# Norms of the first 512 tokens moved into the attention's last periods, and the feed-forward part as two shifted chains

## The chip, the cores and the metric

The kernel runs on all 8 cores of one Trainium2 chip. Each core does the whole of its batch row (1024 tokens) up to the second attention, and a quarter of it (256 own tokens) after that; the cores exchange nothing. The metric is the device time of the slowest core in microseconds (us), the median of several executions. A core has five engines with a queue of their own: PE (TensorE, matmuls), DVE (VectorE), ACT (ScalarE), POOL (GpSimd) and SP (SyncE, which here only issues DMAs). Each engine takes its instructions strictly in the written order; between engines the kernel orders the work by semaphores, written by hand.

## The reference

```python
x = L0_attn_data                       # (2, 1024, 128)
x = x + LN(attention16(LN(x)))         # 16 heads of 64, softmax over 1024 keys
x = x + LN(ffn_moe(LN(x)))             # below
x = x + LN(linear_attention8(LN(x)))   # no softmax
x = x + LN(moe8_gelu(LN(x)))           # 8 experts, top 2
# ffn_moe(x):
s      = sigmoid(x @ enc_W + enc_b)            # 128 -> 256
cont   = s @ s2c_W + s2c_b                     # 256 -> 64
logits = tanh(cont @ rW1 + rb1) @ rW2 + rb2    # 64 -> 64 -> 8
gates  = top 2 of softmax(logits), normalised
h      = relu(cont @ We1[e] + be1[e])          # 8 experts, 64 -> 128
out    = sum_e gates[e] * (h @ We2[e] + be2[e])
m      = sigmoid(out @ c2s_W + c2s_b)          # 64 -> 256
return LN(sigmoid(m @ dec_W + dec_b)) * ln_g + ln_b
```

## The kernel before

`attention` works on 8 pairs of heads, and for each pair on 2 halves of 512 tokens. A half is 4 periods of two key tiles; so there are 64 periods, n = 0 to 63, eight to a pair. `places(n)` says what each period does beside its two score tiles: `first` and `second` are maxima for the next half, `early` and `late` are projections, rows of shifts, sums and outputs, which all use one PSUM bank called `misc`. In a period PE makes the scores of two key tiles (L387), ACT takes their exponential (L638), PE multiplies the two tiles of the period before with the values (L408), POOL adds the exponentials up over the keys (L1006), and DVE finds maxima (L787).

Six times in the attention SP loads a share of the 29 tensors of the later stages (`load_ffn_weights`, L1155); the last share is issued in pair 6, behind the inversion of half 11's sums. All loads count on one semaphore, `ffn_loaded`.

The last two halves (14 and 15, 512 tokens each) end in another way than the rest: `sum_tokens` (L431) sums the keys' totals as columns, `project_raw` (L454) projects the unnormalised heads, and DVE scales and adds them (L838, L854). With L854 the attention's output y is complete (`y_added` 3).

`behind_attention` starts there. Both halves of 512 tokens (index p = 0, 1) go through every stage one right behind the other: statistics of y, its root on ACT, residual, statistics of x, root, normalising; PE turns x (L1308); encode (L1330 to L1332), condense (L1340), route and gate (L1346 to L1353), eight expert hidden layers (L1362, L1363) whose relu ACT and DVE take, four pairs of expert outputs (L1383), the gates spread over rows (L1396), spread (L1404), decode (L1415, L1420). The choice of two experts (`pick_two`) is made once for all 1024 tokens. In the gaps PE runs matmuls that nobody reads (`keep_warm`, L88). The weights of this part are split into leading and remaining parts here, ACT making the leading parts (L1650 to L1653) and POOL the rest (L1286, L1288); the weights of the second attention are turned by PE (L1315, L1318). Then come the norms, the Gram matrix of the normalised tokens (L1429), the linear attention, and the experts of the own tokens (L1495 to L1507).

## Time and profile before

| | us |
|---|---|
| median of 3 runs | 495.84 (495.77 to 496.3) |
| profiled execution, its own time | 495.09 |
| span of its slowest core, core 5 | 493.3 |
| spans of the other seven cores | 487.8 to 490.3 |
| PE busy in the span of core 5 | 468.4 (95%) |
| POOL, DVE, ACT busy | 314.4, 281.0, 259.4 |
| last weighing of the attention (L408) ends, core 5 | 368.6 |
| first encode (L1330) starts, core 5 | 385.67 |
| last decode (L1420) ends, core 5 | 431.3 |
| Gram matrix (L1429) starts, core 5 | 445.65 |

The profile shows one execution. A line of a timeline gives the start and the length in us, the engine, the line of the kernel, what is written from what, and in brackets the idle time ahead of it and the instruction that ended it. PE's instructions overlap a little, so their lengths add up to more than the time between starts. A window's line gives the busy time of each engine in it and, after them, the granted clock of TensorE as a share of 2.4 GHz (1.00 is 2.4 GHz, 0.50 is 1.2 GHz).

### The profile page before, as it was taken

How to read it: one execution, taken by the hardware profiler on the slowest of the kernel's cores; microseconds unless marked ns; L12 is line 12 of the kernel's file. 1: busy time of each engine (PE TensorE's matmuls, PEld its weight loads, DVE VectorE, ACT ScalarE, POOL GpSimd, SP SyncE). 2: the span in 40 equal slices, each digit the busy share in tenths (PEclk: the TensorE clock that was granted, in tenths of full speed). 3: DMA queues.
4: the chain of work that ended last, by engine and by line, in shares of the span. 5: the costliest groups of instructions: out<-in, count | busy, mean ns of one | idle time of the engine just before them, and what ended most of it. 6: DMA issues, size and time to landing. Idle time of an engine off the chain costs nothing.

```text
span 493.3 us, 7325 instructions; the slowest of 8 cores (487.8 to 493.3 us)
## 1 busy us (share of the span) xinstructions
PE 468.4 (95%) x2720; PEld 248.1 (50%) x2720; DVE 281.0 (57%) x529; ACT 259.4 (53%) x393; POOL 314.4 (64%) x181
## 2 busy tenths in 40 slices
PE   4989999999999999999999999999999999968995
PEld 2554445444544544454444544545555454524795
DVE  5765555555566566656656565655258335594533
ACT  4764555555464555555565464554434664432554
POOL 4447687887979789797888888879943735000000
PEclk9999999999999999999999999999988979999999
DMA  4100000221010110105102000000004600000000
GB/s 114 35 13 0 2 19 15 53 9 34 2 43 2 33 28 5 33 2 81 26 9 35 2 22 18 19 22 2 22 2 146 196 0 1 2 0 1 1 1 13
DMA packets 30936, 13.07 MB, mean 27 GB/s; under 512 B 17450, under 2 KB 27828, under 8 KB 30900
## 3 DMA queue, kind: packets, MB, share of 16 engines
q1 hardware_dynamic: 30900, 12.60, 11.2%
q8 instruction: 22, 0.36, 0.3%
q14 instruction: 14, 0.11, 0.1%
HBM read 12.34 MB, written 0.19 MB: 25 GB/s over the span
## 4 chain that ended last, share of the span: by engine, by line
PE 88%; DVE 5%; ACT 4%; DMA 1%; POOL 1%; issue 1%; SPq 0%; DVEq 0%; POOLq 0%
PE pv L408 24%; PE scores L387 18%; PE mx L341 10%; PE misc L443 3%; PE misc L319 3%; PE D_half L88 2%; PE misc L418 2%; PE misc L321 2%; PE misc L320 2%; PE A_half L1507 1%; PE scores L393 1%; PE B_half L1507 1%; PE B_half L1383 1%; PE misc L314 1%; PE misc L360 1%; DVE stats_half L1024 1%
## 5 line engine op out<-in xcount | busy, mean ns | idle before, releaser
L1006 POOL TENSOR_TENSOR key_sum<-key_sum,probs 128x1024 f32<-128x1024 f32 (+1 forms) x96 | 222.7, 2319 | 27.9 <-ACT probs L638 17.8
L787 DVE TENSOR_REDUCE maxima<-mx 128x2 f32<-128x1024 f32 x120 | 147.0, 1225 | 116.6 <-PE mx L341 116.6
L638 ACT ACTIVATE probs<-scores 128x1024 f32<-128x1024 f32 x128 | 124.4, 1024 | 68.1 <-PE scores L387 55.8
L408 PE MATMUL pv<-probs,v 128*64 128x512 f32 x512 | 124.3, 607 | 0.0
L341 PE MATMUL mx<-ka,q_hi 64*128 64x512 f32 x248 | 63.7, 509 | 0.0
L408 PEld LDWEIGHTS pv<-probs,v 128*64 128x64 f32 x512 | 31.3, 137 | 54.9 <-issue 48.5
L387 PE MATMUL scores<-q_hi,kd_hi 64*128 64x512 f32 x256 | 54.1, 417 | 0.0
L387 PE MATMUL scores<-q_hi,kd_lo 64*128 64x512 f32 x256 | 50.9, 392 | 0.0
L387 PE MATMUL scores<-q_lo,kd_hi 64*128 64x512 f32 x256 | 50.7, 390 | 0.0
L341 PEld LDWEIGHTS mx<-ka,q_hi 64*128 64x128 f32 x248 | 23.5, 185 | 42.9 <-issue 22.5
L1006 POOL TENSOR_TENSOR key_sum<-probs 128x1024 f32<-128x1024 f32 (+1 forms) x16 | 37.0, 2315 | 5.4 <-ACT probs L638 5.4
L990 POOL TENSOR_TENSOR heads_out<-raw,inv_sum 128x512 f32<-128x512 f32 x14 | 17.9, 1279 | 30.4 <-DMA inv_sum<-inv_sums 30.4
L387 PEld LDWEIGHTS scores<-q_hi,kd_lo 64*128 64x128 f32 x256 | 24.3, 184 | 5.4
L387 PEld LDWEIGHTS scores<-q_lo,kd_hi 64*128 64x128 f32 x256 | 24.3, 185 | 5.1
L387 PEld LDWEIGHTS scores<-q_hi,kd_hi 64*128 64x128 f32 x256 | 24.4, 187 | 3.9 <-ACT probs L638 0.8
L661 ACT COPY row_sum<-misc 128x256 f32<-128x256 f32 x14 | 5.2, 374 | 37.8 <-PE misc L418 37.8
L658 ACT CAST shift<-misc 128x512 bf16<-128x512 f32 x16 | 9.4, 587 | 23.5 <-PE misc L360 23.5
L88 PE MATMUL C_half<-ident_bf 128*128 128x512 bf16 x66 | 16.3, 380 | 5.2 <-ACT rstd_half L1035 3.5
L644 ACT COPY raw<-pv 128x512 f32<-128x512 f32 x16 | 9.4, 588 | 18.2 <-PE pv L408 18.2
L319 PE MATMUL misc<-xT_hi,w_hi 128*128 128x512 f32 x32 | 16.2, 507 | 0.0
L443 PE MATMUL misc<-w_out,heads_out 128*128 128x128 f32 x112 | 16.2, 288 | 0.0
L443 PEld LDWEIGHTS misc<-w_out,heads_out 128*128 128x128 f32 x112 | 13.6, 191 | 3.6 <-issue 3.6
(342 smaller groups left out, 654.7 us busy)
## 6 DMA issues: line engine op xcount, KB each, us to landing
inv_sum<-inv_sums SPq DMA_DIRECT2D x28, 128.0 KB, 2.9
w_raw<-in_L_ffn_W_dram SPq DMA_DIRECT2D x8, 256.0 KB, 5.7
w<-in_L_ffn_W_dram SPq DMA_DIRECT2D x8, 256.0 KB, 7.2
w_raw<-in_L_attn_W_qkv_dram SPq DMA_DIRECT2D x8, 128.0 KB, 2.3
sum_cols<-row_sum SPq DMA_DIRECT2D x56, 1.0 KB, 1.7
x<-in_L_attn_data_dram SPq DMA_DIRECT2D x4, 128.0 KB, 3.1
probs<-in_L_attn_W_qkv_dram SPq DMA_DIRECT2D x2, 256.0 KB, 5.2
w_out<-in_L_attn_W_out_dram SPq DMA_DIRECT2D x1, 512.0 KB
```

What stands on the lines that cost most here:

```text
L88: nc.tensor.matmul(bank[:, 0:BANK], m.ident_bf[:, :], m.ident_bf[:, :].unsqueeze(1).broadcast_to([P, TILES, P]), start=True, stop=True)
L319: nc.tensor.matmul(out[:, :], w_hi[:, j, :], xT_hi[:, cols], start=True, stop=False)
L320: nc.tensor.matmul(out[:, :], w_lo[:, j, :], xT_hi[:, cols], start=False, stop=False)
L321: return nc.tensor.matmul(out[:, :], w_hi[:, j, :], xT_lo[:, cols], start=False, stop=True)
L341: last = nc.tensor.matmul(out[:, h, :], q_hi[st % 2][HALF[h], tok], ka[st % 2][HALF[h], C[kc]], start=True, stop=True)
L387: last = nc.tensor.matmul(out[:, h, :], keys[b][HALF[h], tok], queries[b][HALF[h], C[c]], start=restart and part == 0, stop=not restart an ...
L408: last = nc.tensor.matmul(pv[HALF[h], :], v[:, kt, cols], probs[:, u % RING, h, :], start=kt == 0, stop=kt == KEY_TILES - 1)
L443: last = nc.tensor.matmul(out[:, tok], heads_out[:, tok], w_out[:, half // 2, :], start=True, stop=True)
L638: nc.scalar.activation(probs[:, u % RING, :, :], scores[u % 2][:, :, :], ACT.Exp, scale=HD ** -0.5).then_inc(s["exp_done"], 1)
L787: nc.vector.tensor_reduce(maxima[:, i // 2, :, i % 2], mx[:, :, :], X, ALU.max).then_inc(s["mx_free"], 1)
L990: nc.gpsimd.tensor_tensor(heads_out[:, :], raw[:, :], inv_sum[:, :], ALU.mult).then_inc(s["normalised"], 1)
L1006: nc.gpsimd.tensor_tensor(key_sum[half % 2][:, heads, :], old, probs[:, u % RING, heads, :], ALU.add).then_inc(s["keys_added"], 1)
```

## The change

1. In the attention: ACT makes the leading parts of the feed-forward weights in periods 50 and 51 (pair 6), behind a wait for all 29 loads; POOL clears buffers at the start of half 2 and makes the remaining parts at the start of half 13; DVE reorders the small weights in period 57 and PE turns them in period 58.
2. The projection of half 14 moves from period 62 to period 61. Behind it DVE takes the statistics of y of the first 512 tokens, makes 1/sqrt by eight small instructions of its own (`inverse_root`), adds the residual, and later takes the statistics and the root of x and normalises, between its additions of the last keys. Of the last half POOL adds key tiles 1 to 5; DVE adds tiles 6 and 7 of both heads.
3. Behind the attention the two halves are two chains with gates of their own (`pick_best`, `pick_next`, `apply_weights`), the second one starting later; the PSUM banks are dealt out anew, and the instructions of PE, ACT, DVE and POOL are interleaved by hand. The norms behind decode are reordered so that the first half goes ahead.

The core of the diff:

```diff
-        early = [("q", st + 1, 0)] if nxt else []
+        early = [("q", st + 1, 0)] if nxt else [("turn_weights", 0)]
-        late = [("sum", 2 * st)] if nxt else [("token_sum", 2 * st)]
+        late = [("sum", 2 * st)] if nxt else [("token_sum", 2 * st), ("token_proj", 2 * st)]
-            second = [("token_proj", 2 * st)]
...
 # scalar, at the end of period n
+                if n == (LAST - 1) * PERIODS + 2:
+                    act.wait_ge(s["ffn_loaded"], 16 * FFN_LOADS)
+                    nc.scalar.copy(f.e1_hi[:, :, :], f.e1_raw[:, :, :])
+                elif n == (LAST - 1) * PERIODS + 3:
+                    nc.scalar.copy(f.enc_hi[:, :], f.enc_raw[:, :])
+                    nc.scalar.copy(f.r1_hi[:, :], f.r1_raw[:, :])
+                    nc.scalar.copy(f.dec_bias[:, :], f.dec_b[0:M0, :]).then_inc(s["w_hi"], 1)
+            nc.scalar.activation(m.b_qk[:, 0, 0:1], m.eps[:, 0:1], ACT.Sigmoid)
...
 # vector, last = n - 60
+                if n == LAST * PERIODS + 1:
+                    prepare_small()
+                if last == 1:
+                    dve.wait_ge(s["mx_free"], in_mx[("token_proj", NORMAL)] + 1)
+                    first_stats(first_y)
+                    first_root(1)
+                elif last == 2:
+                    add_last_keys(4)
+                    add_last_keys(5)
+                    first_residual()
+                elif last == 3:
+                    add_last_keys(6)
+                    add_last_keys(7)
+            first_stats(first_x)
+            first_root(2)
             invert_tokens(HALVES - 1)
+            first_normal()
             add_tokens(("token_proj", HALVES - 1))
...
 # gpsimd
+                if half == 2:
+                    clear_buffers()
+                elif half == HALVES - 3:
+                    rest_ffn_weights()
-                for kt in range(1, KEY_TILES):
+                for kt in range(1, POOL_KEYS + 1 if half == HALVES - 1 else KEY_TILES):
...
+def inverse_root(nc, ch, w, tiles):
+    var, scaled, square, z = (a[:, 0:tiles] for a in (w.mv[:, :, 1], w.scaled_var, w.square, w.rstd))
+    ch.link(nc.vector.tensor_scalar(scaled, var, EPS, ROOT_SCALE, ALU.add, ALU.mult))
+    ch.link(nc.vector.tensor_scalar(z.bitcast(I32), scaled.bitcast(I32), -0.5, ROOT_SEED, ALU.mult, ALU.add))
+    for step in ROOT_STEPS:
+        ch.link(nc.vector.tensor_tensor(square, z, z, ALU.mult))
+        ch.link(nc.vector.tensor_tensor(square, square, scaled, ALU.mult))
+        ch.link(nc.vector.scalar_tensor_tensor(out=z, in0=square, scalar=step, in1=z, op0=ALU.subtract, op1=ALU.mult))
...
 # tensor, behind the attention
-            prepare_weights()
-            keep_warm(nc, m, D[0], 9)
-            pe.wait_ge(s["residual"], 1)
-            keep_warm(nc, m, D[0], 13)
             turn_x(0)
-            turn_x(1)
-            for stage in (encode, condense):
-                for p in R2:
-                    stage(p)
+            pe.wait_ge(s["last_inverted"], 2)
+            keep_warm(nc, m, D[1], 6)
+            encode(0)
+            condense(0)
+            keep_warm(nc, m, D[1], 9)
+            pe.wait_ge(s["cont_lo"], 1)
+            expert_hidden(0, 0)
...
+            expert_out(0, 3)
+            encode(1)
+            turn_gates(0)
+            condense(1)
...
 # vector, behind the attention
-            for p in R2:
-                y_stats(p)
+            split_x(0)
+            norms[1].stats(n[1], y1)
+            norms[1].own_root(n[1], TILES)
+            residual(1, y1, 0)
+            x_stats(1)
+            condense(0)
+            norms[1].own_root(n[1], TILES)
```

On ACT, in pair 6, around periods 50 and 51, stood (the scores' exponentials are `probs`, `q_hi` and `kd_hi` the queries and keys of the next pair, `shift` the row of maxima of half 13):

```order
L638 ACTIVATE probs<-scores0 128x1024 [waits keys_added,weighed,scores_ready]
L638 ACTIVATE probs<-scores1 128x1024 [waits keys_added,weighed,scores_ready]
L599 ACTIVATE q_hi1<-misc,b_qk 128x512 [waits misc_full]
L638 ACTIVATE probs<-scores0 128x1024 [waits keys_added,weighed,scores_ready]
L638 ACTIVATE probs<-scores1 128x1024 [waits keys_added,weighed,scores_ready]
L607 ACTIVATE kd_hi1<-misc,b_qk 128x256 [waits misc_full]
L608 CAST kd_hi1<-misc 128x256
L658 CAST shift<-misc 128x512 [waits misc_full]
L638 ACTIVATE probs<-scores0 128x1024 [waits keys_added,weighed,scores_ready]
```

and stands now:

```order
L650 ACTIVATE probs<-scores0 128x1024 [waits keys_added,weighed,scores_ready]
L650 ACTIVATE probs<-scores1 128x1024 [waits keys_added,weighed,scores_ready]
L611 ACTIVATE q_hi1<-misc,b_qk 128x512 [waits misc_full]
L730 CAST e1_hi<-e1_raw 128x1024 [waits ffn_loaded]
L650 ACTIVATE probs<-scores0 128x1024 [waits keys_added,weighed,scores_ready]
L650 ACTIVATE probs<-scores1 128x1024 [waits keys_added,weighed,scores_ready]
L619 ACTIVATE kd_hi1<-misc,b_qk 128x256 [waits misc_full]
L620 CAST kd_hi1<-misc 128x256
L674 CAST shift<-misc 128x512 [waits misc_full]
L732 CAST enc_hi<-enc_raw 128x256
L733 CAST r1_hi<-r1_raw 128x64
L734 CAST dec_bias<-dec_b 64x128
```

The copy of the expert weights now stands between the two pairs of exponentials, with the wait for all loads, and three smaller ones behind the copy of the shift row; nothing is taken away there.

On DVE at the end of the attention stood, from the additions of key tiles 2 and 3 on (`key_sum1` is the sum over the last half's keys, `y` the attention's output, `inv_tok` the inverted sums):

```order
L892 TENSOR_TENSOR key_sum1<-key_sum1,probs 128x512 [waits last_keys,exp_done] x2
L838 SCALAR_TENSOR_TENSOR y<-mx,inv_tok,y 128x128 [waits misc_free,mx_full]
L838 SCALAR_TENSOR_TENSOR y<-mx,inv_tok,y 128x128 x3
L838 SCALAR_TENSOR_TENSOR y<-mx,inv_tok,y 128x128 [waits y_added]
L838 SCALAR_TENSOR_TENSOR y<-mx,inv_tok,y 128x128 x3
L892 TENSOR_TENSOR key_sum1<-key_sum1,probs 128x512 [waits last_keys,exp_done] x4
L819 RECIPROCAL inv_tok<-misc 128x8 [waits misc_full]
L838 SCALAR_TENSOR_TENSOR y<-mx,inv_tok,y 128x128 [waits misc_free,mx_full,last_inverted]
L838 SCALAR_TENSOR_TENSOR y<-mx,inv_tok,y 128x128 x3
L854 TENSOR_TENSOR y<-y,heads_out 128x512 [waits last_scaled,y_added]
L1024 BN_STATS stats_half0<-y 128x6 [waits y_added]
L1024 BN_STATS stats_half0<-y 128x6 x3
```

and stands now, from the middle of the first root on:

```order
L1145 SCALAR_TENSOR_TENSOR rstd_half0<-square0,rstd_half0 128x4 [waits data_dve]
L1143 TENSOR_TENSOR square0<-rstd_half0 128x4 [waits data_dve]
L1144 TENSOR_TENSOR square0<-square0,scaled_var0 128x4 [waits data_dve]
L1145 SCALAR_TENSOR_TENSOR rstd_half0<-square0,rstd_half0 128x4 [waits data_dve]
L917 TENSOR_TENSOR key_sum1<-key_sum1,probs 128x512 [waits last_keys,exp_done,data_dve]
L917 TENSOR_TENSOR key_sum1<-key_sum1,probs 128x512 [waits last_keys,exp_done]
L1152 SCALAR_TENSOR_TENSOR x<-y,rstd_half0,x 128x128 x4
L1160 SCALAR_TENSOR_TENSOR own_shift<-mv0,rstd_half0 128x2
L917 TENSOR_TENSOR key_sum1<-key_sum1,probs 128x1024 [waits keys_added,last_keys,exp_done,residual]
L917 TENSOR_TENSOR key_sum1<-key_sum1,probs 128x1024 [waits last_keys,exp_done]
L1129 BN_STATS stats_half0<-x 128x6 x4
L1132 BN_AGGR mv0<-stats_half0 128x2 [waits data_dve]
```

The additions of tiles 4 and 5 have moved behind the root of the first 512 tokens, those of tiles 6 and 7 behind their residual and become twice as wide, and the statistics of x follow them ahead of the inverted sums.

On PE behind the last weighing (`misc` the sums of the last half's keys, `mx` its projection) stood:

```order
L431 MATMUL misc<-ones,key_sum1 128x1 [waits misc_free,last_keys,keys_added]
L431 MATMUL misc<-ones,key_sum1 128x1 x7
L454 MATMUL mx<-w_out,raw 128x128 [waits mx_free,raw_ready]
L454 MATMUL mx<-w_out,raw 128x128 x7
L88 MATMUL pv<-ident_bf 128x512 x6
L1315 MATMUL D_half1<-ident,qkv_raw 128x128 [waits last_inverted,ffn_loaded]
L1315 MATMUL D_half1<-ident,qkv_raw 128x128 x2
L88 MATMUL D_half0<-ident_bf 128x512 x7
L1318 MATMUL D_half1<-ident,wo_ordered 128x128 [waits wo_ordered]
L88 MATMUL D_half0<-ident_bf 128x512 x9
L88 MATMUL D_half0<-ident_bf 128x512 [waits residual]
L88 MATMUL D_half0<-ident_bf 128x512 x12
```

and stands now:

```order
L437 MATMUL misc<-ones,key_sum1 128x1 [waits misc_free,last_keys]
L437 MATMUL misc<-ones,key_sum1 128x1 x7
L460 MATMUL mx<-w_out,raw 128x128 [waits mx_free,raw_ready]
L460 MATMUL mx<-w_out,raw 128x128 x7
L1463 MATMUL A_half0<-ident,xn_half0 128x128 [waits xn_vector]
L1463 MATMUL A_half0<-ident,xn_half0 128x128 x3
L92 MATMUL D_half1<-ident_bf 128x512 [waits last_inverted]
L92 MATMUL D_half1<-ident_bf 128x512 x5
L1478 MATMUL B_half0<-xT_hi_half0,enc_hi 128x512 [waits split,xT_lo]
```

The sums no longer wait for POOL's part, the turning of the weights is gone from here, and of the matmuls that nobody reads six are left ahead of the first encode.

## Rows read from the trace of the kernel before

**Rows 1.** Span and granted clock of three cores.

```profile
core 2: 488.1 us, clock 0.995
...
core 5: 493.3 us, clock 0.985
...
core 7: 489.8 us, clock 0.994
```

**Rows 2.** Windows of core 5: PE, PEld, DVE, ACT, POOL busy, then clock, DMA.

```profile
358.00:360.00 2.00, 2.00 (x20) 1.74 (x18) 1.27 (x2) 1.53 (x2) 0.43 (x1) 0.69 0.03 8
...
372.00:374.00 2.00, 2.00 (x8) 0.87 (x7) 1.72 (x5) 1.82 (x5) 0.00 (x0) 0.60 0.01 4
...
398.00:400.00 2.00, 2.00 (x6) 1.52 (x6) 1.73 (x8) 1.38 (x2) 0.00 (x0) 0.50 0.00 0
```

**Rows 3.** DMA issues of core 5's SP queue: start, length, line, transfer.

```profile
304.43 0.33 SPq L255 DMA_DIRECT2D inv_sums<-inv_cols  x1
...
307.02 0.58 SPq L1155 DMA_DIRECT2D r_raw<-in_L_ffn_rW_dram  x1
...
308.77 0.43 SPq L1155 DMA_DIRECT2D q_b<-in_L_attn_b_qkv_dram  x1
```

**Rows 4.** Windows of core 5 where the last load lands.

```profile
310.50:310.75 0.25, 0.25 (x2) 0.21 (x3) 0.22 (x1) 0.25 (x1) 0.25 (x1) 1.00 0.35 55
...
310.75:311.00 0.25, 0.25 (x3) 0.18 (x1) 0.25 (x1) 0.25 (x1) 0.25 (x1) 1.00 0.04 0
```

**Rows 5.** Timeline of core 5's ACT: start us, length us, work, idle ahead.

```profile
300.77 0.69 ACT L599 ACTIVATE q_hi<-misc,b_qk 128x512 fp32r<-128x512 f32 x1
...
303.77 1.94 ACT L638 ACTIVATE probs<-scores 128x1024 f32<-128x1024 f32 x2 [2.31 <-PE scores L387]
...
378.36 1.05 ACT L1653 CAST e_hi<-e_raw 128x1024 fp32r<-128x1024 f32 x1
```

**Rows 6.** Timeline of core 5's PE beside them.

```profile
305.68 1.94 PE L408 MATMUL pv<-probs,v 128*64 128x512 f32 x8
...
307.55 0.40 PE L360 MATMUL misc<-ident_bf,neg_max 128*128 128x128 bf16 x4
```

**Rows 7.** Windows with an idle PE: core 7's end, core 5's start.

```profile
488.00:489.80 1.80, 0.00 (x0) 0.00 (x0) 0.00 (x0) 0.00 (x0) 0.00 (x0) 0.50 0.21 73
...
4.00:8.00 4.00, 1.31 (x4) 0.58 (x4) 3.79 (x22) 1.40 (x6) 0.73 (x1) 1.00 0.52 149
```

**Rows 8.** Timeline of core 2's PE, last keys to Gram.

```profile
366.99 1.95 PE L431 MATMUL misc<-ones,key_sum 128*128 128x1 f32 x16 [0.37 <-POOL key_sum L1006]
...
383.63 0.50 PE L1330 MATMUL B_half<-xT_hi_half,enc_hi 128*128 128x512 f32 x1 [0.53 <-DVE xT_lo_half L1755]
...
424.03 2.05 PE L1420 MATMUL A_half<-dec,spikes_half 128*128 128x128 f32 x16
...
440.47 2.02 PE L1429 MATMUL B_half<-xn_half 128*128 128x129 f32 x16 [0.85 <-ACT xn_half L1063]
```

**Rows 9.** Window of core 2 that holds most of the feed-forward part.

```profile
394.00:432.00 38.00, 35.16 (x154) 17.62 (x155) 22.05 (x70) 20.68 (x37) 11.21 (x11) 1.00 0.00 1
```

**Rows 10.** Timeline of core 2's DVE at the end of the attention.

```profile
359.63 2.29 DVE L838 SCALAR_TENSOR_TENSOR y<-mx,inv_tok,y 128x128 f32<-128x128 f32 x8 [0.68 <-PE mx L454]
...
361.83 2.30 DVE L892 TENSOR_TENSOR key_sum<-key_sum,probs 128x512 f32<-128x512 f32 x3
...
371.38 0.69 DVE L854 TENSOR_TENSOR y<-y,heads_out 128x512 f32<-128x512 f32 x1
```

**Rows 11.** Timeline of core 5's DVE in the norms.

```profile
374.14 0.87 DVE L1024 BATCH_NORM_STATS2 stats_half<-y 128x6 f32<-128x128 f32 x4
...
375.05 0.38 DVE L1027 BATCH_NORM_AGGREGATE mv<-stats_half 128x2 f32<-128x6 f32 x4
...
376.87 1.14 DVE L1735 SCALAR_TENSOR_TENSOR x<-y,rstd_half,x 128x128 f32<-128x128 f32 x4
...
382.06 0.16 DVE L1047 SCALAR_TENSOR_TENSOR shift<-mv,rstd_half 128x4 f32<-128x4 f32 x1
```

More of the change, by code:

```diff
@@ L1046, in factors, with shifts @@
         self.inverse(w, tiles)
+        self.shifts(w, tiles)
+    def shifts(self, w, tiles):
         self.nc.vector.scalar_tensor_tensor(
@@ L1303, in gpsimd @@
                                         ).then_inc(s["mixed"], 1)
+            pool.wait_ge(s["gates"], 2)
+            for e in range(EXPERTS // 2, EXPERTS):
+                split_w1(e)
         def tensor(pe):
@@ L1594, in scalar @@
             norms = [Norms(nc, act, s, p, m.eps) for p in R2]
+            norms[0].done, norms[1].done = 3, 2
             def apply_half(p, src, out):
@@ L1847, in vector @@
+            norms[1].apply(n[1], list_of(half(m.x, 1)), list_of(xn[1]), VECTOR_TILES).then_inc(s["xn_vector"], 1)
+            relu(0, 2)
+            relu(0, 4)
+            pick(0)
+            split_x(1)
+            relu(0, 6)
+            dve.wait_ge(s["gap"], 1)
+            pick_next(nc, ch, g0[0], rank)
+            make_gates(0)
             split_gates(0)
             weigh(0, 0)
-            split_gates(1)
-            for k in range(1, PAIRS0):
-                relu(1, 2 * k - 1)
-                weigh(0, k)
@@ L1853, in vector @@
-            relu(1, EXPERTS - 1)
-            for k in range(PAIRS0):
-                weigh(1, k)
+            condense(1)
+            weigh(0, 1)
+            weigh(0, 2)
+            relu(1, 1)
+            weigh(0, 3)
+            pick(1)
+            relu(1, 4)
+            pick_next(nc, ch, g0[1], rank)
+            make_gates(1)
+            split_gates(1)
+            weigh(1, 0)
+            weigh(1, 1)
+            add_second(1)
+            weigh(1, 2)
+            add_second(2)
+            weigh(1, 3)
@@ L1864, in vector @@
             again_stats(1)
-            for stage in (add_ffn, x_stats, x_apply):
-                for p in R2:
-                    stage(p)
+            norms[1].inverse(n[1], TILES)
+            residual(1, list_of(post[1]), 1)
+            x_stats(1)
+            x_apply(0)
+            norms[1].factors(n[1], TILES)
+            x_apply(1)
             dve.wait_ge(s["gram_sum"], 2)
```

604 lines of the change are left out of this document (333 added, 271 removed).

## The prediction

> **What bounds the kernel now.** I read the spans of the cores first. Core 5 is the slowest, 493.3 us, against 488.1 us on core 2, with the same program; only the granted clock differs [rows 1]. In the windows core 5 has stretches at 0.5 of full speed while PE is 100% busy, near 360, 372 and 400 us [rows 2]; in the one near 372 only idle matmuls ran; core 7 has one such stretch in the feed-forward part and ends 1.7 us behind core 2. So a low stretch on the path costs about 1.7 us, and the long one on core 5 the rest of its 5.2, about 3.4. I work out the change on core 2, which has none on its path, and add them back at the end.
>
> Up to 367 us PE is busy without a gap: between the last weighing with values of one period and the next thing in its queue nothing is idle [rows 6]. A microsecond lost by PE there is lost for good. Behind it come a chain of norms on DVE and ACT from the last sums at 366.99 to the first encode at 383.63, then the feed-forward part to the last decode, 424.03 + 1.9 = 425.9, then norms again until the Gram matrix at 440.47 [rows 8], ending near 442.4. In 38 us of the feed-forward part PE is busy for 35.16, so it is bound by PE [rows 9].
>
> **The change, first part: ACT's new wait in pair 6.** In period 50 ACT ends with the copy of q, 300.77 + 0.69 = 301.46, and its next exponentials start at 303.77 [rows 5]. The new instruction between them waits for all 29 loads. The last four are issued by SP from 307.02 to 308.77 + 0.43 = 309.2, behind the inversion of half 11 at 304.43 [rows 3], which itself needs DVE's work of period 51. The change leaves this queue alone, and nothing in front of it depends on the exponentials that are now late. The DMA engines still move 55 GB/s up to 310.75 and nothing after [rows 4]. So the wait ends at about 310.9; the cast takes 1.05 [rows 5], of which about 0.95 passes before the next instruction can start: the exponentials start at 311.85, not 303.77, 8.1 us late.
>
> Who waits for them: PE can still do the scores, the second maximum, the key projection and the weighing of period 51, to 305.68 + 1.87 = 307.55. Next in its queue is the shift row of half 13 [rows 6], which needs `misc`, which needs DVE's remainder of the keys, which needs ACT's copy of them, which stands behind the late exponentials. Before, that chain was done at about 307.4. So PE is released at 307.4 + 8.1 = 315.5 and loses 315.5 − 307.55 = **8.0 us** (7.5 to 8.5). POOL only gets ahead by it. The three further casts behind the shift row take about 0.7 us in a gap of 0.8 us: nothing.
>
> **The clock after it.** PE then has stood still for 8 us. After core 7's last matmul the granted clock falls to 0.50 within the last 5 us of the span, but between 4 and 8 us on core 5 PE is busy for only 1.31 of 4 us, after having done nothing at all, and the clock reads 1.00 [rows 7]. By the first row PE comes back at 1.2 GHz, and a low stretch in the bound part costs 1.7 to 3.4; by the second it costs nothing. I take **2.5**, bounds 0 and 3.4, since the first row follows a busy PE as here. The Trainium skill (TensorE: Matmul & The Clock Gate, "What's actually happening") says that half speed is the default and that activity releases it; by it the start of the span would read 0.50, which it does not, and the 2.5 would stand without doubt.
>
> **The rest of the attention.** Turning four weight blocks on PE in period 58 adds **0.5** us (a norm's 128x128 blocks are turned at this rate behind the attention; 0.4 to 0.9). POOL's 3.7 us in half 2 and 3.4 us in half 13 (what the same instructions take behind the attention now) are hidden: it is busy for 314.4 of 493.3 us, waits for the inverted sums in each half, and the sums that need it come a period later. DVE's 1.1 us in period 57 lie in gaps of more than that. If these covers were gone, each would cost 1 to 2 us.
>
> **The end of the attention.** On core 2, the projection of half 14 now ends at about 358.2 instead of 359.6. DVE then has: adding the two heads 2.29, to 360.5; statistics 0.87 + 0.38 [rows 10, 11], to 361.8; the root. Its eight instructions are as small as the 0.16 at the end of [rows 11], about 0.2 from start to start with the wait: 1.6, to 363.4. Tiles 4 and 5 at 0.72 each (2.30 for three) [rows 10], to 364.85; residual 1.14 + 0.16, to 366.1; tiles 6 and 7, twice as wide, 1.3 each (twice the narrow one's 0.69, less what starting a second one costs), to 368.75. The sums start then, 1.8 us later than 366.99. Behind them on DVE: statistics 1.25, root 1.6, inversion 0.2, to 371.9; four normalisings 1.15, to 373.05; adding 1.13 and 0.69, to 374.9 (y was complete at 371.38 + 0.69 = 372.07); the remainder of the turned x 0.7, to 375.6. The first encode starts at 375.65 instead of 383.63: **−8.0** (−6.5 to −8.5). What is gone from the path is the second half's norms and ACT's roots; what is late next is DVE's queue.
>
> **The feed-forward part.** Before, 425.9 − 383.6 = 42.3 us with some 38 of PE work. Now PE has only the first half at first: encode 1.4, condense 1.7, then it waits, since DVE splits `cont` only behind the second half's statistics, root, residual and statistics: 375.6 + 1.25 + 1.6 + 1.15 + 1.25 + 0.75 = 381.7. That is 6.1 us for 3.1 of work. The rest of the matmuls, 35.3 us, follow with two places where I see a gap: 1.3 us where the second condense waits for spikes and copies behind each other on ACT, and 0.2 for the last decode. 6.1 + 35.3 + 1.5 = 42.9: **+0.6** (−3 if ACT and DVE never hold PE up and the gates come early, +3 if they do as in the first 6 us once more).
>
> **The norms behind.** The first half's work can start 4 us before the last decode ends, but DVE has all of it: from the first decoded half to the second half's last factors I count 17 to 18 us of DVE instructions, two to three more than its queue before has left at that point, as the own root adds 1.6 and nothing is dropped. Against 16.4 us from decode to the end of the Gram matrix I get 16.2: **−0.2** (−1.5 to +1). Behind it nothing changes.
>
> **The sum.** 8.0 + 2.5 + 0.5 − 8.0 + 0.6 − 0.2 = +3.4 on core 2. Low stretches: the slowest core had 5.2 us of them; I keep that (3.5 to 6.5). Against the profiled execution's 495.09 that gives 498.5; the median of the runs stands 0.75 above that execution, so I forecast **499.0**.
>
> **The rivals.**
> - *The wait in pair 6 costs nothing.* If all loads had landed by 301.5, the 8.0 and 2.5 fall away: 499.0 − 10.5 = 488.5, faster. It decides at 9.4 us before the 310.9 that I read. Against it stands that SP issues the last load at 308.77 [rows 3]; for it, only that I may have the period wrong by some. It is the case on the other side. 0.12.
> - *The chains save more.* The lower end of the feed-forward term, −3, and of the norms, −1.5: 499.0 − 5 = 494, faster. For it speaks that the two halves no longer wait for one choice of gates; against it that PE is busy for 35.16 of 38 us already [rows 9]. 0.14.
> - *The clock stays high after the stand-still*, as in the first us of the span [rows 7]: 496.4, no change by what can be told. 0.13.
> - *A low stretch at the head of the chain.* From the last weighing to the first encode PE has 9 us with sums on single columns, small blocks and six idle matmuls. Before, the sums and the projection alone were followed by the low stretch near 372 on core 5 [rows 2], which cost nothing. Now it would lie on encode, condense and turning: +1.4 to +3.4, 501.5. 0.16.
> - *The forecast*, 497 to 501: 0.45.
>
> **How the numbers follow.** A measurement of this kernel tells 0.2%, 1.0 us. Faster than 494.85: 0.12 + 0.14 = 0.26. Within: 0.13. Slower than 496.83: 0.45 + 0.16 = 0.61. The range leaves out the first rival and a little above: 492.5 to 503. As both signs are held by cases, the likeliest one's own range is 496.9 to 501.5.
>
> **What would show it.** In the new trace ACT's cast of the expert weights starts at 310 to 311 us, with 9 us of idle time ahead of it that a DMA ends, and PE shows a gap of 8 us ahead of the shift row of half 13, then windows at a clock of 0.5 to 0.8. The last weighing ends near 377 to 378 on a core without another low stretch, the sums start 2 us behind it, the first encode 9 us behind it, the last decode 43 us behind the first encode. I am wrong if ACT has no gap at period 50, if PE finds other work during it, or if the feed-forward part takes less than 40 us.

## The result, and the profile after

The changed kernel is slower: 509.57 us median (506.73 to 509.9, 4 runs) against 495.8 for the kernel before, a ratio of 1.0278 (95% interval 1.0250 to 1.0306), 13.8 us. The forecast was 499.0 with a range of 492.5 to 503: the sign was right, the size was not. Executions in which the cores of one die or of both ran at a lower clock throughout are left out of the medians and ratios below, and the numbers of runs are those of the runs kept.

All eight cores are slower, and they have moved apart. Spans of the changed kernel's cores (us, and mean granted clock of TensorE), beside [rows 1]:

```profile
core 3: 497.7 us, clock 0.976
...
core 5: 497.2 us, clock 0.976
core 6: 507.5 us, clock 0.958
core 7: 499.9 us, clock 0.976
```

Where the time goes is seen at five places of PE's queue: the end of the last weighing of the attention, the start of the last sums, the first encode, the end of the last decode, and the start of the Gram matrix. I read them from PE's timeline in the one profiled execution of each kernel, for the core that the forecast was worked out on, for the slowest core, and for their counterparts after (core 3 has no low clock between 393 and 446 us, core 6 is the slowest):

| us | before, core 2 | after, core 3 | before, core 5 | after, core 6 |
|---|---|---|---|---|
| last weighing ends | 366.6 | 380.0 | 368.6 | 383.6 |
| last sums start | 367.0 | 382.8 | 369.0 | 386.4 |
| first encode | 383.6 | 390.1 | 385.7 | 395.0 |
| last decode ends | 426.1 | 436.8 | 431.2 | 445.1 |
| Gram starts | 440.5 | 449.7 | 445.7 | 459.0 |
| span | 488.1 | 497.7 | 493.3 | 507.5 |

The stretches between them, from the same numbers (last weighing to first encode 17.0, 10.1, 17.0, 11.4; first encode to last decode 42.5, 46.7, 45.6, 50.0) say that the attention ends 13.4 to 15.0 us later, that the head of the feed-forward part is 5.6 to 6.9 us shorter, and that the feed-forward part itself is 4.3 to 4.5 us longer.

**The stand-still in pair 6.** ACT's and PE's timelines of core 6 (start us, length us, work, idle time ahead and what ended it), answering to [rows 5, 6]:

```profile
300.73 0.69 ACT L611 ACTIVATE q_hi<-misc,b_qk 128x512 fp32r<-128x512 f32 x1
312.16 1.04 ACT L730 CAST e_hi<-e_raw 128x1024 fp32r<-128x1024 f32 x1 [10.74 <-DMA q_b<-in_L_attn_b_qkv_dram]
313.11 1.93 ACT L650 ACTIVATE probs<-scores 128x1024 f32<-128x1024 f32 x2
```

```profile
305.64 1.94 PE L413 MATMUL pv<-probs,v 128*64 128x512 f32 x8
316.67 0.58 PE L365 MATMUL misc<-ident_bf,neg_max 128*128 128x128 bf16 x4 [9.09 <-DVE kd_lo L828]
```

It is the chain that the prediction named: ACT stands until the last load has landed, PE runs out of work at 307.6 and waits for the remainder of the keys. The gap is 7.97 to 9.09 us on the eight cores, half of them above 8.5. The clock behind it, in windows of core 3 (from:to, then the stretch, busy us of PE, PEld, DVE, ACT and POOL, granted clock, DMA):

```profile
309.00:310.00 1.00, 0.00 (x0) 0.00 (x0) 0.00 (x0) 0.00 (x0) 0.00 (x0) 1.00 0.57 117
310.00:311.00 1.00, 0.00 (x0) 0.00 (x0) 0.00 (x0) 0.00 (x0) 0.00 (x0) 0.61 0.21 39
...
319.00:320.00 1.00, 1.00 (x8) 0.81 (x8) 0.05 (x1) 0.44 (x1) 1.00 (x2) 0.50 0.00 0
320.00:321.00 1.00, 1.00 (x8) 0.28 (x6) 0.00 (x0) 0.61 (x2) 1.00 (x3) 0.77 0.00 0
321.00:322.00 1.00, 1.00 (x7) 0.50 (x5) 0.79 (x1) 1.00 (x1) 1.00 (x1) 1.00 0.00 0
```

PE comes back at 316.5 and works at 0.50, which is 1.2 GHz, until about 320.5: some 2.1 us of full-speed work lost.

**A second gap, which the prediction did not have.** In period 57 PE waits for DVE's maxima. DVE's timeline on core 6, then GpSimd's (POOL's), then PE:

```profile
347.39 0.68 DVE L854 TENSOR_TENSOR y<-misc,y 128x512 f32<-128x512 f32 x1
347.99 2.41 DVE L923 COPY wo_ordered<-wo 128x128 f32<-128x128 f32 x1
350.43 2.49 DVE L925 TENSOR_TENSOR dec_bias<-dec_b,dec_bias 1x128 fp32r<-1x128 f32 x1
352.99 0.12 DVE L928 MEMSET rank<- 128x1 f32 x8
353.12 0.38 DVE L929 TENSOR_REDUCE same_head<-ident 128x8 f32<-128x128 f32 x1
353.42 1.21 DVE L809 TENSOR_REDUCE maxima<-mx 128x2 f32<-128x1024 f32 x1
```

```profile
345.38 2.38 POOL L1119 TENSOR_TENSOR key_sum<-probs 128x1024 f32<-128x1024 f32 x1
347.90 4.88 POOL L1119 TENSOR_TENSOR key_sum<-key_sum,probs 128x1024 f32<-128x1024 f32 x2
```

```profile
354.69 0.50 PE L346 MATMUL mx<-ka,q_hi 64*128 64x512 f32 x2 [3.14 <-DVE maxima L809]
```

A copy of 128x128 takes 2.41 us and a subtraction in a single partition 2.49 us. POOL's two additions run from 347.90 to 352.78; DVE's two operations end where they end. On cores 5 and 7, where the copy falls into a pause of POOL, the same copy takes 0.26. The copy and the subtraction are blocked until POOL's instruction has ended. The maxima, the sum into `y` and the reduction of `same_head` have one operand in SBUF or none, and are not held: 0.38 us for `same_head` beside POOL's third addition. But one operand alone does not decide it, since the copy has only one too. The Trainium skill (SBUF — State Buffer, "Who interferes with whom") says just that: a VectorE instruction with two inputs in SBUF, or a copy in a two-port mode, and a GpSimd instruction that reads SBUF exclude each other for the whole instruction. The trace agrees on the subtraction, with 2.49 us for 128 elements; the copy is held as well, and whether it ran in such a mode no view shows. PE's gap is 0.85 to 1.57 us on six cores, where only the subtraction is held for long, and 3.14 and 3.15 us on cores 6 and 4, where both are; there the clock drops once more (355 to 359 us on core 6).

**The end of the attention.** DVE, POOL and PE of core 3, answering to [rows 10, 8]:

```profile
375.24 0.89 DVE L1140 TENSOR_SCALAR scaled_var<-mv 128x4 f32<-128x4 f32 x1
376.17 0.17 DVE L1141 TENSOR_SCALAR rstd_half<-scaled_var 128x4 int32<-128x4 int32 x1
...
380.20 2.55 DVE L917 TENSOR_TENSOR key_sum<-key_sum,probs 128x1024 f32<-128x1024 f32 x2
```

```profile
373.40 2.71 POOL L1119 TENSOR_TENSOR key_sum<-key_sum,probs 128x512 f32<-128x512 f32 x2 [1.71 <-ACT probs L650]
```

```profile
382.80 1.95 PE L437 MATMUL misc<-ones,key_sum 128*128 128x1 f32 x16 [2.83 <-DVE key_sum L917]
...
387.89 2.77 PE L92 MATMUL D_half<-ident_bf 128*128 128x512 bf16 x6
390.09 0.99 PE L1478 MATMUL B_half<-xT_hi_half,enc_hi 128*128 128x512 f32 x1
```

The sums start 2.8 us behind the last weighing, where they started 0.4 behind it. The first instruction of the root takes 0.89 instead of 0.17 us and ends at 376.13, where POOL's additions end at 376.11: it is held too, with one operand in SBUF. DVE works without a pause from there to the last keys, so these 0.7 us are in the 2.8.

**The feed-forward part.** PE's busy time in it, core 2 before, then core 3 after (up to the first expert, and from there to the last decode):

```profile
383.63:426.08 42.45, 40.69 (x171) 1.00 0.12 30
```

```profile
390.09:396.35 6.26, 6.26 (x22) 0.84 0.96 276
396.35:436.81 40.46, 38.29 (x167) 1.00 0.23 60
```

### The profile page after: what moved, and what is told of

Same layout as the page of the kernel before. It is cut to its first block, busy times and chain, and to the rows that moved or that the text cites. A ratio compares the mean times of both kernels' runs of the same rounds, so it can differ in the third digit from the quotient of the medians.

```text
span 507.5 us, 7298 instructions; the slowest of 8 cores (497.2 to 507.5 us)
## 1 busy us (share of the span) xinstructions
PE 470.6 (93%) x2689; PEld 251.5 (50%) x2689; DVE 298.4 (59%) x582; ACT 255.1 (50%) x387; POOL 311.9 (61%) x179
## 4 chain that ended last, share of the span: by engine, by line
PE 83%; DVE 8%; ACT 4%; DMA 2%; issue 1%; SPq 1%; DVEq 0%; ACTq 0%
PE pv L413 22%; PE scores L392 17%; PE mx L346 10%; PE misc L449 3%; PE misc L324 3%; PE D_half L1528 2%; PE scores L398 1%; PE misc L423 1%; PE A_half L1651 1%; PE misc L326 1%; PE misc L325 1%; PE B_half L1651 1%; DVE stats_half L1129 1%; PE misc L319 1%; PE misc L437 1%
## 5 line engine op out<-in xcount | busy, mean ns | idle before, releaser
L1119 POOL TENSOR_TENSOR key_sum<-key_sum,probs 128x1024 f32<-128x1024 f32 (+1 forms) x94 | 219.9, 2339 | 38.8 <-ACT probs L650 29.8
L413 PEld LDWEIGHTS pv<-probs,v 128*64 128x64 f32 x512 | 31.4, 137 | 55.4 <-issue 48.3
L392 PE MATMUL scores<-q_hi,kd_lo 64*128 64x512 f32 x256 | 51.3, 394 | 0.0
L92 PE MATMUL C_half<-ident_bf 128*128 128x512 bf16 x66 | 17.6, 410 | 4.3 <-ACT rstd_half L1187 4.2
L449 PEld LDWEIGHTS misc<-w_out,heads_out 128*128 128x128 f32 x112 | 13.5, 191 | 3.6 <-issue 3.6
```

The lines of the kernel that those rows point to most:

```text
L92: nc.tensor.matmul(bank[:, 0:BANK], m.ident_bf[:, :], m.ident_bf[:, :].unsqueeze(1).broadcast_to([P, TILES, P]), start=True, stop=True)
L392: last = nc.tensor.matmul(out[:, h, :], keys[b][HALF[h], tok], queries[b][HALF[h], C[c]], start=restart and part == 0, stop=not restart an ...
L413: last = nc.tensor.matmul(pv[HALF[h], :], v[:, kt, cols], probs[:, u % RING, h, :], start=kt == 0, stop=kt == KEY_TILES - 1)
L449: last = nc.tensor.matmul(out[:, tok], heads_out[:, tok], w_out[:, half // 2, :], start=True, stop=True)
L1119: nc.gpsimd.tensor_tensor(key_sum[half % 2][:, heads, :], old, probs[:, u % RING, heads, :], ALU.add).then_inc(s["keys_added"], 1)
```

## The experiments

**e1_loads: the wait alone taken away.**

```
-                if 1 <= st < LAST:
-                    load_ffn_weights(sp, m, s, st - 1, LAST - 1)
+                if 1 <= st < LAST - 1:
+                    load_ffn_weights(sp, m, s, st - 1, LAST - 2)
```

> The changed kernel with one edit: the 29 feed-forward loads are issued over five pairs instead of six, so that the last one has landed a whole pair (about 42 us) before ScalarE's casts in period 50 ask for it. No instruction on TensorE, VectorE, ScalarE or GpSimd moves. Theory (the wait for the loads costs its gap and the half clock behind it): the 9.1 us gap ahead of 316.67 us and the granted clock of 0.50 up to 321.5 us both go, 9.1 + 2.4 = 11.5 us, so 509.6 - 11.5 = 498.1 us (range 496.5 to 499.5), and ScalarE's cast shows no idle time ended by a DMA. Rival (the casts themselves, 1.05 us and their followers, are too long for the place): a gap of 1 to 3 us stays in period 50 and the time is 500 to 503 us. Rival (the stall only shifted work that is late anyway at the end of the attention): over 503 us.

495.36 us median (492.62 to 498.34, 10 runs), 14.2 less than the changed kernel and 0.9967 of the kernel before (0.9941 to 0.9994), which stood at 496.8 beside these runs and at 495.8 beside the changed kernel. ACT's cast follows its predecessor at once (302.24 behind the copy of q at 301.66 + 0.69, core 1); the gap and the low clock behind it are gone on all cores. More went than the 11.5 expected, and the time lies below the expected range. By the five places, the slowest core (507.5, now 491.9) wins 13.5 us to the last weighing, because no core is held twice in period 57 any more (gaps 1.16 to 1.50 on all eight), and 3.6 us in the feed-forward part of the traced execution, which takes 46.4 to 46.7 us on all eight cores where four of the changed kernel's took 49.9 to 50.0. The casts cost nothing that can be seen. Behind the Gram's start it loses 2.8 us again (51.4 instead of 48.6), to a lower clock that the last section shows. In the middle of the cores the last weighing ends at 369.0 us, 11.1 earlier than in the changed kernel and 2.1 later than before.

**e4_stall: the wait alone put into the kernel before.**

```
+                if n == (LAST - 1) * PERIODS + 2:
+                    act.wait_ge(s["ffn_loaded"], 16 * FFN_LOADS)
```

> The kernel before with one line added: ScalarE waits in period 50 for all 29 feed-forward loads, at the place where the changed kernel does, and uses nothing of them there; no work is moved. Theory (the wait alone, without any cast behind it, costs the time in which the 43 ns-to-2 us queue of loads on SyncE has still to land): a PE gap of 7 to 8 us that ends at about 315 us, half clock for 5 us behind it (2.4 us), and 495.8 + 10.0 = 506 us (504.5 to 507.5): the casts that the changed kernel has behind the wait are then worth the last 1.1 us of its 9.1 us gap. Rival (the casts, not the wait, make the gap): under 499 us.

505.76 us median (505.56 to 508.25, 4 runs), 1.0189 of the kernel before (1.0151 to 1.0226): +9.4 us for one line that waits and does nothing, as expected. Core 2:

```profile
312.37 1.94 ACT L638 ACTIVATE probs<-scores 128x1024 f32<-128x1024 f32 x2 [10.40 <-DMA q_b<-in_L_attn_b_qkv_dram]
...
315.93 0.58 PE L360 MATMUL misc<-ident_bf,neg_max 128*128 128x128 bf16 x4 [7.79 <-DVE kd_lo L808]
```

The gap is 6.98 to 7.79 us without the casts, and 7.97 to 9.09 with them: the cast of 1.04 us ahead of the exponentials is the difference, as expected. The last weighing ends at 376.6 us in the middle of the cores, 9.7 later than before. The 9.4 us of the whole time are not as clean: from the Gram's start to the end cores 4 to 7 take 51.0 to 51.2 us, where cores 0 to 3, and all cores of the kernel before, take 47.6 to 47.7; the last section comes to that. So the end of the attention is the better measure: of the 13.1 us by which it is late in the middle of the cores, the wait and what it sets off are 9.7 (put in alone) to 11.1 (taken out alone).

**e2_small and e3_both: DVE's two blocked operations moved to POOL.**

```
             def rest_ffn_weights():
                 pool.wait_ge(s["w_hi"], 1)
+                nc.gpsimd.tensor_copy(f.wo_ordered[...], f.wo[...]).then_inc(s["wo_ordered"], 1)
+                pool.wait_ge(s["wo_ordered"], 1)
+                nc.gpsimd.tensor_tensor(f.dec_bias[REST_ROW, :], ..., ALU.subtract).then_inc(s["dec_bias"], 1)
+                pool.wait_ge(s["dec_bias"], 1)
```

with the two instructions taken out of `prepare_small`; e3_both has the edit of e1_loads too.

> The changed kernel with one edit: the copy into wo_ordered and the subtraction for dec_bias (1x128) are done by GpSimd at the start of half 13's key sums, beside the other rests, instead of by VectorE in period 57. VectorE keeps the eight memsets and the reduction of same_head there. Theory (these two VectorE operations, with both operands in SBUF, are held until the 2.4 us addition that GpSimd is running has ended): the PE gap of 0.85 to 3.15 us that ends at 351 to 355 us goes on all eight cores, VectorE's row of maxima follows within 0.6 us of its matmuls, and the slowest cores (4 and 6, blocked twice) win 3.1 us and up to 1.6 us of low clock: about 505 us (503.5 to 506.5), the 9 us stall in period 50 staying as it is. Rival (VectorE is simply full in period 57, whatever GpSimd does: its two operations' own work is only 0.3 us): the gap stays and the time stays at 509 us or more. Rival (GpSimd has no room in half 13 for 0.9 us more): a new gap ahead of the key sums of 1 us, 506 to 508 us.

> Both edits of the two runs ahead of it (loads over five pairs; the two small operations on GpSimd). Theory (the two costs are separate and add): 498.1 less the 1.5 to 4.7 us of the second gap, 494.5 us (493 to 496.5), with the last weighing of the attention ending at 366.5 to 368 us as before, the sums 2.5 to 2.8 us behind it and the first encode at 377 to 379 us. What is left against 495.8 is then the head that is some 6 us shorter less a feed-forward part that is 4 to 7.5 us longer. Rival (the costs overlap): as e1_loads within 1 us.

In both, no core has a gap in period 57 of 0.8 us or more, so the operations and not a full DVE made it; POOL has room for them. The times of e2_small, 515.8 to 517.8 us in six runs, say nothing of the edit: in each of them two to six cores have a mean clock of 0.92, in the profiled one cores 4 to 7. Cores 0 to 3 end the last weighing at 377.9 to 378.7 us there, against 378.8 to 380.1 on the same cores of the changed kernel. e3_both: 494.5 us median (492.46 to 497.48, 8 runs), ratio 0.9967 (0.9938 to 0.9997). The last weighing ends at 367.1 to 368.9 us, 367.9 in the middle of the cores against 369.0 in e1_loads. The second gap by itself is worth about 1 us where cores are held once; its 3.1 us on two cores are gone in e1_loads already, so they came from where the stall had put POOL and DVE against each other. That e3_both is faster than e1_loads was expected, by 3.6 us; the medians, 494.5 and 495.4, and the equal ratios do not show it.

**e5_warm: ten warming matmuls ahead of the last sums, on e3_both.**

```
+            keep_warm(nc, m, scores[0][:, 0, :], 10)
             sum_tokens(HALVES - 1)
```

> e3_both with one edit: ten warming matmuls (128x512 bf16, 0.23 us each at full clock, into a bank of the scores that is free by then) between the last weighing of the attention and its sums, where TensorE stands still 2.82 us for VectorE's last keys. Theory (that stand-still is what drops the granted clock to 0.50 over some 7 us of the head, where e3_both has 3.4 us of lost clock on most cores): the clock stays at 1.00 there, the 32 matmuls of sums and raw projection take 1.95 + 1.2 us again instead of up to 3.6 + 2.1, the first encode comes 1.3 us earlier than the 7.3 to 8.4 us behind the sums that e3_both shows, and the time is 1 to 2 us under e3_both's, 494.8 us (493.5 to 496.0). Rival (the first encode hangs on VectorE alone, which is busy without a gap from the keys to the first normalised tile): clock full, first encode and time unchanged within 0.4 us. Rival (the drop comes later instead, in the single-chain part of the feed-forward): sum of lost clock and time unchanged.

493.06 us median (492.53 to 493.61, 5 runs), where 494.8 was expected; of the kernel before only two runs stand beside it, 492.84 and 493.59, so the ratio is 0.9999 (0.9977 to 1.0020): no gain over the kernel before is shown, and e3_both was not run beside it. In the trace the low clock at the head halves on seven cores (372 to 380 us in e3_both, 373 to 377 here) and the first encode comes 6.8 to 7.3 us behind the sums, against 6.8 to 8.4 in e3_both: 0.8 us in the median of the cores, where I expected 1.3. Five of the eight cores fall to 0.50 near 405 us, so the rival of a drop that comes later holds for some.

**e6_pool: the last two keys divided between POOL and DVE again.** `POOL_KEYS` is 7 instead of 5, on e3_both, and the sums wait for POOL's additions again.

> e3_both with one edit: the last half's key sums 6 and 7 are divided between GpSimd and VectorE again as in the kernel before (GpSimd one head, VectorE the other, 128x512 each), instead of whole on VectorE (128x1024, 2.55 us for the two). Theory (VectorE is the bound from the weighing's end to the first encode, so each us taken off it comes off the end): VectorE saves about 1.1 us, of which the lock gives some back, the sums start 1.3 to 2.0 us behind the last weighing instead of 2.82, the first encode 0.8 us earlier, 495.6 us (494.5 to 496.5). Rival (VectorE's operations with two SBUF inputs are held for GpSimd's 1.3 to 1.7 us additions, now two more of them beside the residual and the keys): nothing gained or 0.5 to 1 us lost, sums 2.8 us or more behind the weighing.

The theory lost, the rival won: the sums start 3.8 us behind the last weighing on six cores, not 1.3 to 2.0, and later than with the wide additions on DVE. The one time, 493.81, is too few for a ratio. The reason stands in DVE's and POOL's timelines of core 0:

```profile
364.34 0.16 DVE L1146 SCALAR_TENSOR_TENSOR rstd_half<-square,rstd_half 128x4 f32<-128x4 f32 x1
364.54 1.18 DVE L1144 TENSOR_TENSOR square<-rstd_half 128x4 f32<-128x4 f32 x1
365.75 0.16 DVE L1145 TENSOR_TENSOR square<-square,scaled_var 128x4 f32<-128x4 f32 x1
365.95 1.18 DVE L1146 SCALAR_TENSOR_TENSOR rstd_half<-square,rstd_half 128x4 f32<-128x4 f32 x1
```

```profile
364.42 2.68 POOL L1120 TENSOR_TENSOR key_sum<-key_sum,probs 128x512 f32<-128x512 f32 x2 [0.74 <-ACT probs L649]
```

Operations on four columns, 0.16 us each, last 1.18 when one of POOL's two additions is running. DVE's additions of tiles 6 and 7 are 1.1 us shorter than in e3_both, its two held operations 2.0 us longer, and DVE ends 1.0 us later: moving work from DVE to POOL lengthened DVE's own list.

**e7_nofill: the 15 warming matmuls at the head of the feed-forward part taken out.**

> e3_both with one edit: the 15 warming matmuls at the head of the feed-forward (6 ahead of the first encode, 9 behind the first condense) are left out. Theory (they stand in time in which the single first chain waits for ScalarE and VectorE anyway; the feed-forward part is 4 us longer than before because of those waits and not because of the fillers): from the first encode to the last decode it stays 46.0 to 46.7 us at full clock, with 2 to 3 us more idle TensorE; the clock may fall there on more cores, at 1.7 to 3.4 us each, so the time is 496.4 us + 0 to 3 (495.5 to 500). Rival (the fillers themselves hold back the encode and the first expert): the part falls to 44 to 45 us and the time to 494.5 us or less.

On core 7, which has low clock only at its head, the part takes 47.06 us with PE busy for 43.33 of them; core 4 of e3_both, with the fillers, takes 46.44 with 43.85. So they stand in waiting time: the part does not shrink. On five other cores it takes 51.5 to 52.9 us, with longer stretches at 0.50. 495.39 us median (3 runs); ratio 1.0044 (1.0015 to 1.0074), to only two runs of the kernel before.

**e8_poolwarm** (e6_pool with six warming matmuls ahead of the sums):

> e6_pool with six warming matmuls ahead of the sums. Theory: both gains, 494 us (492.8 to 495.5). Rival: no better than the better one of e5_warm and e6_pool.

495.38 us median (3 runs), inside the expected range, but no better than e5_warm's 493.06: the rival. Its trace has seven cores at 485.3 to 487.0 us, the shortest group seen, and core 7 at 493.8. Core 7 alone fell to 0.50 at 404 to 412, 421 to 426 and 442 to 449 us.

**e9_condense, e10_tail: warming matmuls at the two other pauses**, on e5_warm.

```
             turn_gates(0)
+            keep_warm(nc, m, C[0], 4)
             condense(1)
...
-            keep_warm(nc, m, C[0], 16)
+            keep_warm(nc, m, C[0], 26)        (e10_tail only)
```

> e5_warm with one edit: four warming matmuls (0.85 us at full clock) into a free bank ahead of the second chain's condense, where TensorE stands still 0.92 us for ScalarE's expert_outs and spikes. Theory (that pause and the 64-column products behind it are what comes ahead of the fall of the clock at 401 to 411 us that half of the cores of e5_warm show, and that makes their part from first encode to last decode 49.5 to 50.0 instead of 46.4 us): no core falls there, all eight take 46.3 to 46.7 us for the part, the slowest core ends at 487 to 488 instead of 491 us and the time is 490.5 us (489.5 to 492.5). Rival (which cores fall has nothing to do with the 0.92 us): three to five cores still show a stretch at 0.50 near 405 us and the time stays at 493 us. Rival (the fillers delay the condense): the part 46.8 to 47.5 us on every core.

> e9_condense with one edit: ten more warming matmuls behind the last decode (26 instead of 16), where TensorE stands still 2.5 to 3.5 us for ScalarE's square roots. Theory (this pause drops the clock at 434 to 446 us and makes the Gram products 3.8 instead of 2.0 us on some cores): the drop goes, 0 to 1.5 us off the slowest core, 0.5 us in the median: 490 us (489 to 492). Rival (the Gram waits for VectorE's normalised tiles whatever the clock): unchanged within 0.4 us. Rival (ten are too many): the part between last decode and Gram grows above 12.9 us.

e9_condense fills its pause and the clock falls all the same, on seven of eight cores. Core 0, PE's timeline and a window:

```profile
394.56 1.03 PE L92 MATMUL C_half<-ident_bf 128*128 128x512 bf16 x4
395.64 1.93 PE L1491 MATMUL D_half<-spikes_half,s2c 128*64 128x512 f32 x4
```

```profile
402.00:404.00 2.00, 2.00 (x9) 1.72 (x8) 1.34 (x2) 0.23 (x1) 1.44 (x2) 0.50 0.00 0
```

My theory on the 0.92 us pause is false, and the rival (three to five cores fall, 493 us) nearer. Core 6, which did not fall, takes 46.4 us for the part, six of the others 49.6 to 50.1 and core 0 51.2. e10_tail is alike in the feed-forward part. The last stretch of low clock, between 435 and 445 us, which four cores of e9_condense have, is gone on all cores, and from the Gram to the end all take 48.3 us, where cores 1, 3 and 6 of e9_condense took 48.9, 49.0 and 50.0. The time from last decode to Gram is 13.7 to 13.9 us on all cores. Six cores of e9_condense had 13.8 to 13.9 there too, but core 6, whose feed-forward part takes 46.4 and here 47.0 us, had 12.8 and has 13.7: there that much filling delays the Gram by 0.9 us, and takes from the gain in clock. The times are 492.94 us median for e9_condense (8 runs), ratio 0.9962 (0.9944 to 0.9981), and 492.4 for e10_tail (6 runs), ratio 0.9953 (0.9928 to 0.9978). Both missed their expected 490.5 and 490. They lie 0.4 and 0.5% below the kernel before; by the medians, against 494.0 of its 9 runs, that is 1.0 and 1.6 us. Mended, the change is at most a small gain.

## Where the prediction was wrong, and where it was right

Three steps of the prediction failed. "The slowest core had 5.2 us of them; I keep that": it is 9.8. "6.1 + 35.3 + 1.5 = 42.9" for the feed-forward part: it is 46.7, with 38.3 us of matmuls in place of the 35.3. "DVE's 1.1 us in period 57 lie in gaps of more than that": PE has a gap of 0.85 to 3.15 us there. The new wait, the largest term, was right in mechanism, and in size within 0.5 us in the middle of the cores.

The prediction's own terms, measured core 2 before against core 3 after, and then the spread:

| term | forecast | measured | miss |
|---|---|---|---|
| last weighing: stall, clock, turning weights | +11.0 | +13.4 | +2.4 |
| last weighing to first encode | −8.0 | −6.9 | +1.1 |
| first encode to last decode | +0.6 | +4.3 | +3.7 |
| last decode to Gram and the rest | −0.2 | −1.1 | −0.9 |
| slowest core above that core | 5.2 | 9.8 | +4.6 |

The misses sum to 10.9 of the 11.1 us between the forecast for the profiled execution, 498.5, and its 509.6. All but one lie on the same side, so hardly anything cancelled.

*The wait of ACT in period 50: right in place, chain and nearly in size.* Forecast 8.0, measured 8.5 in the middle of the cores. The wait ended at 310.8 to 312.5 us, forecast 310.9. The first rival, that all loads had landed by then, is dead: in e4_stall the wait alone makes a gap of 7.0 to 7.8 us.

*The clock behind it: right.* 2.5 forecast, about 2.1 by the windows. The rival of a clock that stays high falls with them: the clock of a PE that stood still fell to 0.50 and was still there when work came back. What spoke for this rival was the 1.00 of [rows 7] beside an idle PE at the start of the span, and that row was misread. The clock column shows 1.00 there, but the matmuls do not run at it (core 5 of the kernel before):

```profile
9.89 0.63 PE L320 MATMUL misc<-xT_hi,w_lo 128*128 128x512 f32 x1
...
19.64 0.39 PE L320 MATMUL misc<-xT_hi,w_lo 128*128 128x512 f32 x1
```

```profile
8.00:10.00 2.00, 1.55 (x5) 1.27 (x6) 1.87 (x5) 1.31 (x4) 1.41 (x2) 1.00 0.24 91
```

The same matmul takes 0.63 us at 9.9 and 0.39 at 19.6 us, and 0.63 is what a 128x512 matmul of L1479 takes at a shown clock of 0.50 (core 3 after, 390.88). So PE ran at half speed at the start, and the row is no case of a full clock beside an idle PE.

*"DVE's 1.1 us in period 57 lie in gaps of more than that": wrong.* I took the operations at their own length. Beside POOL they last as long as POOL's instruction, 4.9 us for the two on core 6 and 3.4 on core 3. A wait of DVE's on POOL was in none of the rivals, though the additions of 2.4 us run in nearly all of the last pairs. On core 3 the gap of 1.57 us is most of the 2.4 missed at the last weighing; the first gap, 8.6 instead of 8.0, is another part. On the slowest core it is 3.14. e3_both, without the two operations, ends the last weighing 1.0 us before e1_loads.

*The end of the attention: the mechanism right, 1.1 us too good.* The sums start 2.8 us behind the weighing, forecast 2.1: DVE's list was right but for the 0.7 us for which POOL held the first instruction of the root, the same lock as in period 57. From there to the first encode it is 7.3 us, forecast 6.9, and 8.0 to 8.6 on the seven other cores, because behind the new pause of PE the sums, the projection or the six idle matmuls run at 0.50: the six take 2.77 us on core 3 after and 1.66 on core 4 of e3_both, where the stretch is 6.8. That was the rival "a low stretch at the head of the chain", which came true beside the forecast and not in place of it.

*The feed-forward part: the sum was mis-sized.* I wrote "some 38 of PE work" between first encode and last decode and subtracted from it. The window from 383.63 to 426.08, which stands in none of the prediction's rows, shows 40.69 busy. Up to the first expert my 6.1 us is 6.26. The rest was to be 35.3 of matmuls and 1.5 of gaps: it is 38.29 and 2.2. So my term held 3.0 us too little work. As to why the part is longer than before: without the nine fillers (2.3 us), the second half's turning, which stood ahead of the encode before (0.6), and what the clock of 0.84 in the first 6.26 us took (1.0), 40.6 us of the 44.55 are left; before it is 40.5 (40.69 less 0.2 of a filler). The work is the same. Fillers and idle time grew from 1.9 to 4.5 us, and the rest is the turning and the low clock. e7_nofill shows that the fillers fill waits. That these waits come from one chain alone waiting for ACT and DVE, at its head and at its end, rests on this accounting and is not shown; an order with both halves in step behind norms of the changed kind was not tried.

*The norms behind:* −0.2 forecast. It is −1.6 to the Gram's start and +0.4 behind it on core 3; on the cores with low clock in the feed-forward part it is −0.5 to the Gram's start.

*The spread: wrong.* I kept the 5.2 us of the kernel before. Core 6 stands 9.8 above core 3: 3.6 up to the last weighing (held twice, with low clock behind it), 1.3 at the head, 3.3 in the feed-forward part, 1.1 and 0.5 behind it. The clock was low behind each of the three new pauses of PE, in period 50, in period 57 on cores 4 and 6, and ahead of the sums, and on some cores also where there was no pause (last section); the time is that of the worst core.

What I asked the trace for came out so: cast at 310 to 311 with 9 us idle (310.8 to 312.5 with 9.6 to 10.7), PE gap of 8 us (8.0 to 9.1), clock 0.5 to 0.8 (0.50), last weighing at 377 to 378 (378.7 to 380.1 on six cores, 384 on two), sums 2 us behind (2.8), first encode 9 us behind (10.1 to 11.5), last decode 43 us behind (46.4 to 50.0). None came clearly early.

## What to carry to other kernels

A wait for loads belongs a whole stage behind their issue: one line put the end of the attention 9.7 us later here, because the last of 29 loads was issued at 308.8, 7 us after ACT had come to the wait, and with the loads issued a pair earlier the gap was gone. Count a small VectorE operation at the length of the GpSimd instruction that it may meet, if it reads two operands from SBUF, copies inside SBUF or is a scalar operation inside SBUF like that on `scaled_var` (0.89 instead of 0.17 us), and look for a place where GpSimd rests. Take the busy time of the very stretch that a term is about, not of a smaller one beside it. Where a clock column and the length of a known matmul disagree, go by the matmul.

## What the runs showed of the hardware

*A third level of the granted clock.* In the dense expert matmuls at the end all eight cores of the kernel before are at 1.00; in e1_loads all eight are at 0.81, and in e3_both four are (cores 0, 1, 6 and 7). e1_loads' core 1, then e3_both's cores 1 and 3, the same window of 10 us:

```profile
468.00:478.00 10.00, 10.00 (x77) 10.00 (x76) 3.06 (x8) 5.10 (x11) 0.00 (x0) 0.81 0.00 0
```

```profile
468.00:478.00 10.00, 10.00 (x77) 10.00 (x77) 2.21 (x6) 5.23 (x11) 0.00 (x0) 0.81 0.00 0
```

```profile
468.00:478.00 10.00, 10.00 (x90) 10.00 (x89) 3.08 (x9) 6.03 (x13) 0.00 (x0) 1.00 0.01 2
```

77 matmuls instead of 90 in the same time; from Gram to the end these cores take 51.3 to 51.9 us, core 3 of e3_both 48.3. It is part of why the mended kernels gain so little, though not in every run. The Trainium skill (TensorE: Matmul & The Clock Gate, "Seeing it yourself") knows a limit of 13/16, 0.81, that takes a whole die when several of its cores run dense matmuls. The level agrees; that it takes a whole die does not agree with e3_both, where two cores of each die keep 1.00, nor do the profiled executions of the kernel before and of the changed one, where no core has it. In e4_stall it does take one die and leaves the other: from 480 to 490 us cores 4 to 7 are at 0.81 and cores 0 to 3 at 1.00, and this costs cores 4 to 7 3.4 us. What sets it off was not tried.

*Low clock without a pause.* At 400 to 411 us some cores fall to 0.50 while PE is busy, and the same cores once more at 417 to 425, and filling the one pause ahead of it changed nothing (e9_condense). Cores of one run with the same instructions at the same distance differ. The two together cost 3.0 to 3.6 us of the feed-forward part (49.5 to 50.1 instead of 46.4). Its cause stays open.
